# Attention tails: projections inside the next scores, last sums in bank 0, Pool normalises the rows

## The diff under test

`normalise` is called by Pool, behind each power, in place of VectorE; in the wide attention Pool first waits for all transposed probabilities, because the normalised rows share memory with them. In `attend` the projection of batch b-2 stands between the two halves of the scores of batch b; the sums of the last batch go to bank 0, without the wait for the reciprocal before them; and VectorE adds the third projection to x behind the last quotient, the others right behind their own quotient.

```diff
@@ -850,15 +850,15 @@
         dve.tensor_scalar(self.ve[:, 0, a:b], var, self.eps[0], self.eps[1], ALU.mult,
                           ALU.add).then_inc(self.var.handle, 1)
 
-    def normalise(self, dve, g):
-        self.wait(dve, self.rstd, g + 1)
+    def normalise(self, pool, g):
+        self.wait(pool, self.rstd, g + 1)
         for t in range(*self.GROUPS[g]):
             if self.eps[0] is None:
-                dve.tensor_scalar(self.dst[:, t, :], self.src[:, t, :], self.rs[:, 0, t:t + 1], None,
-                                  ALU.mult).then_inc(self.normed.handle, 1)
+                pool.tensor_scalar(self.dst[:, t, :], self.src[:, t, :], self.rs[:, 0, t:t + 1], None,
+                                   ALU.mult).then_inc(self.normed.handle, 1)
             else:
-                dve.tensor_scalar(self.dst[:, t, :], self.src[:, t, :], self.mv[:, t, 0:1], self.rs[:, 0, t:t + 1],
-                                  ALU.subtract, ALU.mult).then_inc(self.normed.handle, 1)
+                pool.tensor_scalar(self.dst[:, t, :], self.src[:, t, :], self.mv[:, t, 0:1], self.rs[:, 0, t:t + 1],
+                                   ALU.subtract, ALU.mult).then_inc(self.normed.handle, 1)
 
     def keep_last(self, dve):
         k = self.k
@@ -876,6 +876,7 @@
             self.wait(pool, self.var, g + 1)
             half = self.k.c["neghalf"][:, None, 0:b - a].to_broadcast([P, self.n, b - a])
             pool.tensor_tensor(self.rs[:, :, a:b], self.ve[:, :, a:b], half, ALU.pow).then_inc(self.rstd.handle, 1)
+            self.normalise(pool, g)
 
     def tensor(self, pe):
         k = self.k
@@ -939,6 +940,9 @@
 
     def wait(eng, sig, n):
         eng.wait_ge(sig.handle, base[sig] + n)
+
+    def sums(b):
+        return k.ps[:, 5 if b < B - 1 else 0, 0:S]
 
     with k.nc.Block() as block:
         if load:
@@ -989,11 +993,11 @@
                 wait(pe, expd, 2 * b + 2)
                 if b == 0:
                     wait(pe, tkept, 6)
-                else:
+                elif b < B - 1:
                     wait(pe, inverted, b)
                 for i in range(2):
                     for g, quad in enumerate(QUADS):
-                        ins = pe.matmul(k.ps[quad, 5, 0:S], a.ones(i), a.prob(b, g, i), start=i == 0, stop=i == 1)
+                        ins = pe.matmul(sums(b)[quad], a.ones(i), a.prob(b, g, i), start=i == 0, stop=i == 1)
                 ins.then_inc(summed.handle, 1)
                 if b:
                     wait(pe, normed, b)
@@ -1023,15 +1027,16 @@
             scores_by_key(0, 0)
             turn_tops(TILES - 1)
             scores_by_key(0, 1)
-            for b in range(1, B + 2):
-                if b < B:
-                    wait(pe, tkept, 2 * b + 2)
-                    scores_by_key(b, 0)
-                    scores_by_key(b, 1)
-                if b < B + 1:
-                    weigh(b - 1)
+            for b in range(1, B):
+                wait(pe, tkept, 2 * b + 2)
+                scores_by_key(b, 0)
                 if b >= 2:
                     project(b - 2)
+                scores_by_key(b, 1)
+                weigh(b - 1)
+            weigh(B - 1)
+            project(B - 2)
+            project(B - 1)
             if after:
                 keep_busy(k, pe, 6, bank=3)
                 after.tensor(pe)
@@ -1047,31 +1052,30 @@
                                   k.ps[:, 2 * (t % 2):2 * (t % 2) + 2, :].rearrange("p n (g m s) -> p (n g) m s", g=2,
                                                                                     m=a.per), X,
                                   ALU.max).then_inc(topped.handle, 1)
+            def add(b):
+                wait(dve, out_made, b + 1)
+                if b == 0 and row is not None:
+                    wait(dve, based, 1)
+                x = d3[:, 2 * b:2 * b + 2, :]
+                dve.tensor_tensor(x, k.ps[:, 6 + b % 2, 0:S].rearrange("p (t d) -> p t d", d=D), x,
+                                  ALU.add).then_inc(added.handle, 1)
+                if after:
+                    wait(dve, added, b + 1)
+                    after.tile_stats(dve, 2 * b)
+                    if b:
+                        after.deviate(dve, b - 1)
+
             for b in range(B + 1):
                 if b < B:
                     wait(dve, summed, b + 1)
-                    dve.reciprocal(a.inv[:, b % 2, :], k.ps[:, 5, 0:S]).then_inc(inverted.handle, 1)
+                    dve.reciprocal(a.inv[:, b % 2, :], sums(b)).then_inc(inverted.handle, 1)
                     wait(dve, inverted, b + 1)
                     wait(dve, weighed, b + 1)
                     dve.tensor_tensor(a.oT[:, b % 2, :], a.inv[:, b % 2, :], k.ps[:, 4, 0:S],
                                       ALU.mult).then_inc(normed.handle, 1)
-                if b >= 1:
-                    wait(dve, out_made, b)
-                    if b == 1 and row is not None:
-                        wait(dve, based, 1)
-                    x = d3[:, 2 * b - 2:2 * b, :]
-                    dve.tensor_tensor(x, k.ps[:, 6 + (b - 1) % 2, 0:S].rearrange("p (t d) -> p t d", d=D), x,
-                                      ALU.add).then_inc(added.handle, 1)
-                    if after:
-                        wait(dve, added, b)
-                        after.tile_stats(dve, 2 * b - 2)
-                        if b >= 2:
-                            after.deviate(dve, b - 2)
-                        if b == 3:
-                            after.normalise(dve, 0)
+                if b != B - 2:
+                    add(b - 1 if b >= B - 1 else b)
             if after:
-                after.normalise(dve, 1)
-                after.normalise(dve, 2)
                 after.keep_last(dve)
 
         @block.gpsimd
@@ -1354,11 +1358,6 @@
                     self.after.tile_stats(dve, t - 1)
                     if t >= 3:
                         self.after.deviate(dve, (t - 3) // 2)
-                if t == 5:
-                    dve.wait_ge(self.turned.handle, TILES)
-                    self.after.normalise(dve, 0)
-        self.after.normalise(dve, 1)
-        self.after.normalise(dve, 2)
         self.after.keep_last(dve)
 
     def pool(self, pool, normed, done, gated):
@@ -1370,6 +1369,7 @@
             pool.wait_ge(self.inverted.handle, t + 1)
             pool.tensor_tensor(self.e(t), self.e(t), self.a.inv[:, t, :, None].to_broadcast([P, H, SC]),
                                ALU.mult).then_inc(self.normed.handle, 1)
+        pool.wait_ge(self.turned.handle, TILES)
         self.after.pool(pool)
 
     def exps(self, act, u):
```

## The program it belongs to

```python
x = x + _L0_xattn_ref(ctx_1024, _layernorm(x, axis=-1), mask_BxSxS2_ik0, ...)
x = x + _L0_ffn_ref(_layernorm(x, axis=-1), ...)
x = x + _L1_xattn_ref(_layernorm(x, axis=-1), ctx_1024, ...)
...
x = x + _L3_xattn_ref(_layernorm(x, axis=-1), ctx_1024, ..., mask_SxS2_fk0)
x = x + _L3_ffn_ref(_layernorm(x, axis=-1), ...)

# an attention, in short
scores = jnp.einsum('bhqd,bhkd->bhqk', q, k) * scale
attn = jax.nn.softmax(scores, axis=-1)
vals = jnp.einsum('bhqk,bhkd->bhqd', attn, v)
return vals @ W_o + b_o

def _layernorm(x, axis=-1, eps=1e-05):
    m = jnp.mean(x, axis=axis, keepdims=True)
    v = jnp.var(x, axis=axis, keepdims=True)
    return (x - m) / jnp.sqrt(v + eps)
```

## Where the time went without the edit

| | |
|---|---|
| time, median of 3 runs | 550.36 us (550.07 to 550.51) |
| time of the profiled execution | 550.64 us |
| its span in the profile | 548.5 us |
| PE busy | 448.8 us (82%) |
| DVE busy | 328.8 us (60%) |
| ACT busy | 185.9 us (34%) |
| POOL busy | 118.7 us (22%) |
| RECIPROCAL of the sums, L1053, DVE, 128x256 | x16, 1755 ns each |
| Pool's power, L878 | x15, 991 ns each |
| `normalise` on DVE, two operations, L860, 128x128 | x32, 340 ns each (median) |
| `normalise` on DVE, one operation, L857, 128x128 | x8, 280 ns each (median) |

### Its profile

How to read it: one execution, slowest core, us unless ns; L and a number is a source line. 1 busy time by engine, 2 the same in 40 slices (tenths; PEclk the granted TensorE clock), 3 DMA queues, 4 the chain that set the end, 5 groups by cost and what they waited for, 6 DMA issues and landing times. The chain is left out here.

```text
span 548.5 us, 8410 instructions
## 1 busy us (share of the span) xinstructions
PE 448.8 (82%) x3116; PEld 289.8 (53%) x3116; DVE 328.8 (60%) x897; ACT 185.9 (34%) x401; POOL 118.7 (22%) x113
## 2 busy tenths in 40 slices
PE   7899759978999498956879799799989998806960
PEld 5455625456778353433546465556655555606960
DVE  4646749974897633547684854867676517533432
ACT  3462000025743122314146567122215553222530
POOL 6100110030444159515400200130002001150005
PEclk8999969979999788995889999989998999666995
DMA  4897000041000021031550000000000000011012
GB/s 152 328 452 307 1 1 1 0 149 44 1 0 1 1 63 54 22 97 39 218 256 1 1 1 1 2 1 0 2 0 1 1 0 2 1 38 39 1 40 77
DMA packets 11960, 32.87 MB, mean 60 GB/s; under 512 B 976, under 2 KB 9296, under 8 KB 11024
## 3 DMA queue, kind: packets, MB, share of 16 engines
q1 hardware_dynamic: 10896, 30.23, 14.6%
q0 software_dynamic: 1024, 2.10, 1.3%
HBM read 28.13 MB, written 4.19 MB: 59 GB/s over the span
## 5 line engine op out<-in xcount | busy, mean ns | idle before, releaser
L1053 DVE RECIPROCAL work<-ps 128x256 f32<-128x256 f32 x16 | 28.1, 1755 | 43.3 <-PE ps L996 43.3
L878 POOL TENSOR_TENSOR small<-small,consts 128x4 f32<-128x4 f32 (+2 forms) x15 | 14.9, 991 | 172.2 <-DVE small L850 131.5
L136 PE MATMUL ps<-idle 128*128 128x256 bf16 x265 | 45.1, 316 | 5.6 <-DVE x L565 4.5
L1046 DVE TENSOR_REDUCE tops<-ps 128x16 f32<-128x1024 f32 (+1 forms) x32 | 38.9, 1224 | 14.1 <-PE ps L960 13.6
L1098 ACT ACTIVATE work<-ps 128x1024 f32<-128x1024 f32 x32 | 32.1, 1023 | 27.4 <-PE ps L982 27.3
L1553 DVE SCALAR_TENSOR_TENSOR x<-ps,work,x 128x128 f32<-128x128 f32 x128 | 33.6, 341 | 7.0 <-PE ps L1529 6.8
L136 PEld LDWEIGHTS ps<-idle 128*128 128x128 bf16 x265 | 30.1, 117 | 13.7 <-DVE x L565 7.2
L1529 PE MATMUL ps<-wmoe,xnT 128*128 128x512 f32 x64 | 30.3, 629 | 1.4 <-PEq L1488 1.4
L2489 DVE TENSOR_TENSOR work<-ps,work 128x512 f32<-128x512 f32 x22 | 15.2, 691 | 22.5 <-ACT work L2480 22.5
L2480 ACT ACTIVATE work<-ps 128x512 f32<-128x512 f32 x22 | 13.1, 597 | 41.4 <-PE ps L2458 41.4
L1090 ACT ACTIVATE wmoe<-ps 32x128 f32<-32x128 f32 x64 | 17.1, 268 | 24.1 <-PE ps L969 23.6
(11 more groups left out here) (395 smaller groups left out, 983.3 us busy)
## 6 DMA issues: line engine op xcount, KB each, us to landing
wmoe<-moe_in SPq DMA_DIRECT2D x1, 10752.0 KB, 36.8
wmoe<-moe_in SPq DMA_DIRECT2D x1, 4128.0 KB, 18.0
l1a<-l1a_in SPq DMA_DIRECT2D x1, 2113.5 KB, 11.4
wmoe<-l2f_in SPq DMA_DIRECT2D x1, 1945.0 KB, 7.5
wmoe<-moe_in SPq DMA_DIRECT2D x1, 1536.0 KB, 7.4
wmoe<-l0f_in SPq DMA_DIRECT2D x1, 1232.0 KB, 5.2
windows_in<-zero SPq DMA_DIRECT2D x1, 1024.0 KB, 9.9
consts<-consts_in SPq DMA_DIRECT2D x1, 626.5 KB, 4.8
```

The lines of the kernel that those rows point to most:

```text
L136: pe.matmul(k.ps[:, bank, col:col + 256], k.idle[:, 0:P], k.idle[:, 0:256], start=True, stop=True)
L1046: dve.tensor_reduce(tops[:, t, :, 0:a.per], k.ps[:, 2 * (t % 2):2 * (t % 2) + 2, :].rearrange("p n (g m s) -> p (n g) m s", g=2, m=a.per), ...
L1053: dve.reciprocal(a.inv[:, b % 2, :], k.ps[:, 5, 0:S]).then_inc(inverted.handle, 1)
```

## Expected

It took the chain ending each attention, from reciprocal to transposes, as the bound: -0.3 - 0.1 + 0.85 + 0.5 + 1.1 = +2.05 us. Set a little under that sum, it predicted 552.0 us, range 548.8 to 554.4.

## Measured

The edit cost 3.1% of the run time.

The changed kernel takes 564.92 us (median of 4 runs, 562.35 to 566.57). The kernel before took 550.22 us in the same set (545.05 to 550.51, 4 runs). The medians differ by 14.7 us, or 2.7%. The recorded ratio of the two kernels is 1.0309, 95% interval 1.026 to 1.0359, a little above the quotient of the medians; by either, the change is slower and outside the range that was given. The profiled executions agree with the medians: the span went from 548.5 to 562.7 us, by 14.2 us.

A forecast was written before the change was run, and what follows sets the result against it.

The forecast's parts named there:

- the range that was given: Whole changed kernel: 548.8 to 554.4 us around a predicted 552.0 us.
- The last sums no longer wait, and the last quotient is 0.5 us earlier in the masked attentions.: First attention's end: last sums stood idle 0.47 us for the reciprocal before; removing that brings the last quotient 0.5 us earlier.
- as the sum had it: Attention's end: earlier quotient plus four row tiles leaving VectorE's tail, 1.1 us, bring the last variance some 1.5 us earlier.
- The projection, moved between the two halves of the scores, stalls in the unmasked attentions, and their quotient is 0.35 us late.: Unmasked attentions: twice 0.5 us lost, quotient 0.35 us late; with Pool's rows, 0.85 us and 0.5 us slower.
- Pool does power, two rows, power, two rows in one line, and eight rows and three powers in the wide attention.: Attention ends: Pool's line takes 3.9 us from the second variance; wide attention 7.3 us, making it 1.1 us slower.
- A Pool row costs 0.61 us.: Normalised rows: a 128x128 tensor_scalar takes Pool 0.61 us, against 0.30 us for one of a pair on VectorE.
- side sum for a row of 0.54 us: Pool's rows, some 24 in the chains: at 0.54 us each the total would be +0.6 us.
- its own sum: Five attention ends: -0.3 first, -0.1 other masked, +0.85 and +0.5 unmasked, +1.1 wide, together +2.05 us.
- The sum ends with the tails.: Whole kernel: the predicted +2.05 us adds up only terms from the ends of the five attentions.
- The way to the other side, a Pool row of 0.45 us or less.: Pool's rows: at 0.45 us or less, shorter VectorE tails win about 1.9 us, giving 548.5 us; faster had chance 0.25.
- The forecast of slower: Whole kernel: slower was given chance 0.58, same 0.17, faster 0.25.

## Review

### Why the prediction was wrong

The main cause: moving the normalised rows to Pool costs time twice. With the rows alone put back on VectorE the changed kernel took 0.9972 of the time of the kernel before, in place of 1.0309; with the rows alone moved to Pool, the kernel before took 1.0389. The first cost is the chain of instructions that wait for one another at the end of each attention: 7.0 us in the five tails (a tail runs from the first reciprocal of an attention to its last transpose). The second is TensorE's clock: the tails leave TensorE waiting, the clock goes to 1.2 GHz, and the stages behind them, in which nothing was changed, start at half speed. Outside the tails the two profiled executions differ by another 7.2 us; executions of the kernel before differ among themselves by several us, so the size of this part is less sure than that of the first.

- **The last sums no longer wait, and the last quotient is 0.5 us earlier in the masked attentions.** Right, a little small: in the first attention it came 0.73 us earlier, and with the rows on VectorE the two masked tails got 0.71 and 1.00 us shorter. The last variance of the first attention was ready about 1.5 us earlier, as the sum had it, at 57.93 us, but Pool began its power only at 59.02.
- **The projection, moved between the two halves of the scores, stalls in the unmasked attentions, and their quotient is 0.35 us late.** Right, a little small: with the rows on VectorE their tails got 0.60 and 0.54 us longer.
- **Pool does power, two rows, power, two rows in one line, and eight rows and three powers in the wide attention.** Right as a mechanism; the timeline shows Pool without a pause. In the wide attention this line took 9.0 us, where the sum had 7.3 us.
- **A Pool row costs 0.61 us.** This is the term that was mis-sized. The row it was read from multiplies by one scalar. The rows that subtract a mean and multiply by a deviation took 0.80 us, and only the eight of the RMS norm 0.60 us. The prediction had itself said that some 24 rows lie in the chains and that the sum hangs on them: it even leaned towards a shorter row because rows might overlap, which they did not: four took 3.15 us. (Its side sum for a row of 0.54 us, +0.6 us, is a slip; 24 rows shorter by 0.07 us give +0.4 us.) With 0.80 us for the rows of two operations its own sum would have been: first attention +0.5 us (4 x 0.2 us on -0.3), layer 3 +0.7, layer 2 +1.65, the inner one +0.5 (one operation, unchanged), wide +2.7 (8 x 0.2 us on +1.1), together about +6 us. In the same order the tails measured +0.55, +0.42, +2.02, +1.22 and +2.82 us, together +7.0 us. The inner attention of layer 2 misses most: its rows cost what was said, and it still grew by 1.22 us and not 0.5; its quotient, 0.54 us late in place of 0.35, explains 0.2 us of that, and the rest stays open.
- **The sum ends with the tails.** This is the step that failed outright: nothing in the prediction asked what TensorE does while it waits. In the last 5 us of the first tail its busy time fell from 4.09 to 2.53 us and the clock fell with it; the first 16 products of the next stage took 3.57 us instead of 1.93 us. In the 5 us behind the five tails the mean granted clock was 0.50 to 0.56; in the kernel before it was 1.00 behind three of them. Two runs show that the idle time is the cause and not only comes with it. With fillers (small products whose results nobody reads) put into the waits of the changed kernel, the ratio to the kernel before went from 1.0309 to 1.0127 while the chains stayed as long. With the fillers between the transposes taken out of the kernel before, its chains unchanged, the ratio went to 1.0112. The extra fillers of the first of these two runs, put into the kernel before, changed nothing (0.9998).
- **The way to the other side, a Pool row of 0.45 us or less.** It did not come about: the rows took 0.60 and 0.80 us. The forecast of slower was right in sign, but with +2 us it was a seventh of the 14.7 us.

On the first cost the Trainium skill, page "GPSIMD Engine Reference", section "Key points", says that the Vector engine is about twice as fast at elementwise work. The trace agrees in direction and goes further: 796 ns on Pool against 340 ns on VectorE for one row, 2.3 times, and 1.57 us against 0.60 us for a pair, 2.6 times.

On the second, the Trainium skill, page "TensorE: Matmul & The Clock Gate", section "What's actually happening", says that the throttled clock is the default and that activity releases it. The traces agree: behind the starved tails the clock was 0.50 to 0.56, and with their waits filled it stayed at 1.00 to the end of every tail and was 0.73 to 1.00 in the 5 us behind, although every filler result is thrown away.

### What to carry to other kernels

Before work is moved to an engine that seems idle, read the duration of that very form on that engine, with the same number of operations, and count how many of them stand one behind the other in the tail; an engine is free only where nobody waits for its result. Where a tail gets longer or thinner, ask also what TensorE does in it: if its busy share falls, the next stage may start at half clock, as it did behind all five tails here, and the loss shows up where nothing was changed. When waits can't be avoided, fillers sized to fit them can buy much of that second part back (1.0309 became 1.0127), but not the chain. And before a split of a loss by stages is trusted, compare several executions of the same kernel: here they differed by up to 6.7 us.

### What the runs showed that was not expected

- A tensor_scalar of 128x128 f32 on Pool costs by its operations: 604 ns with one, 796 ns with two, whether VectorE was busy or idle beside it. On VectorE the two forms took 280 and 340 ns.
- The clock fell without any long pause. In the first tail of the changed kernel TensorE's single waits are 0.45 to 0.83 us, with transposes and fillers between them; it was busy 2.53 of the last 5.00 us and lost the clock. In the same place, the run with the waits filled was busy 3.86 of 5.00 us and kept the clock to the end of the tail, but lost it some 2 us behind; the kernel before without its fillers was busy 3.30 of 5.00 us and lost it. Elsewhere the kernel before kept it with 3.58 of the last 5.00 us (layer 2). These are observations from a few places, not a bound.
- Removing eight small filler products from each tail of the kernel before, with its chain as long as ever, cost 1.1% of the whole program (0.45 to 1.8%).
